# DLRM tower with a compressed interaction network: GpSimd's queue reordered, half blocks in the middle groups, squares by 64-row tiles

## The diff under test

GpSimd's last block of the third step (s % 4 == 2) was made in every even group; now groups 1 to 13 each have half of it (the rows t = 2, 3; VectorE makes t = 0, 1), and the last two groups the whole. GpSimd makes it ahead of the blocks of layer 0. The squares of both pairs are contracted in one burst, from a copy of x0 with its chunks apart, inside the fourth step instead of in layer 0. The five places of rows are given out in a new order. ScalarE takes layer 2 of pair 0 ahead of the next group's first tiles.

```diff
 POOL_STEPS = [
     s for s in range(1, STEPS)
-    if s % 4 in (0, 1) or (s % 4 == 2 and (s // 4) % 2 == 0) or (s % 4 == 3 and s // 4 >= G - 2)
+    if s % 4 in (0, 1) or s // 4 >= G - 2
 ]
+HALF_STEPS = [s for s in range(4, STEPS) if s % 4 == 2 and s // 4 < G - 2]
...
-            n = 4 * g + 2 * p + i
-            return n % HALVES, n // HALVES + (0 if n % HALVES in (0, 2) else 1)
+            n = 4 * g + 2 * i + p
+            return n % HALVES, n // HALVES + (0 if n % HALVES in (0, 1) else 1)
...
+        def chunk_copy(g):
+            first = x0_dram[g % 2, 0]
+            return sq[:], bass.AP(first.tensor, first.offset, [[N, CHUNKS], [ROW, M], [1, N]])
...
                     load_rep(0, p)
+                    if p == 0:
+                        sp.dma_start(*chunk_copy(0)).then_inc(x0_by_chunk, DMA)
...
                 load_half(g, 0, 0)
+                sp.wait_ge(squares_done, g)
+                sp.dma_start(*chunk_copy(g)).then_inc(x0_by_chunk, DMA)
                 load_rep(g, 1)
+                load_half(g, 1, 0)
                 load_half(g, 0, 1)
-                load_half(g, 1, 0)
                 load_half(g, 1, 1)
...
             def last_block(s):
...
+                first = T // 2 if s in HALF_STEPS else 0
...
                 nc.gpsimd.tensor_tensor(
-                    block_at((s, 3, 1)), x0_b[:, at, :, 1],
-                    xk_pool[:, pool_copy(s) % 2].unsqueeze(1).to_broadcast([P, T, N]), ALU.mult,
+                    pool_block_at((s, 3, 1))[:, first:T], x0_b[:, at, first:T, 1],
+                    xk_pool[:, pool_copy(s) % 2].unsqueeze(1).to_broadcast([P, T - first, N]), ALU.mult,
                 ).then_inc(zp_ready, 1)
...
             def iteration(g):
                 lookups = g + 2 < G
-                if g == 0:
-                    last_block(4 * g + 1)
                 if lookups:
                     look_up(g + 2, range(0, 8))
-                if g > 0:
-                    last_block(4 * g + 1)
+                last_block(4 * g + 1)
                 if lookups:
                     look_up(g + 2, range(8, 16))
+                last_block(4 * g + 2)
                 if g + 1 < G:
                     layer0(g + 1, 0)
-                last_block(4 * g + 2)
                 if lookups:
                     look_up(g + 2, range(16, 24))
                 if g + 1 < G:
                     layer0(g + 1, 1)
-                last_block(4 * g + 3)
                 if lookups:
                     look_up(g + 2, range(24, 32))
+                last_block(4 * g + 3)
                 last_block(4 * g + 4)
...
             def layer0(g, p):
...
-                elif g > 0:
-                    pe.wait_ge(taken, 6 * (g - 1) + 5)
-                pe.wait_ge(sq_ready, g + 1)
-                for c in range(2):
-                    nc.tensor.matmul(to[H * c:H * (c + 1)], w_sq[:, 2 * p + c], sq[:], start=True, stop=False)
...
+            def squares(g):
+                pe.wait_ge(sq_ready, g + 1)
+                if g > 0:
+                    pe.wait_ge(taken, 6 * (g - 1) + 5)
+                for c in range(2):
+                    for p in range(PAIRS):
+                        rows = slice(H * p, H * (p + 1))
+                        last = nc.tensor.matmul(
+                            acc[H * c:H * (c + 1), BANK[0][p]], w_sq[rows, c], sq[rows],
+                            start=(p == 1), stop=(p == 0))
+                last.then_inc(squares_done, 1)
...
                 for j in range(4):
                     if (s, j) == (0, 2):
                         layer0(0, 1)
+                    if (s % 4, j) == (3, 1) and g + 1 < G:
+                        squares(g + 1)
...
-                nc.scalar.activation(sq[:], stage[:], ACT.Square).then_inc(sq_ready, 1)
+            def square(g):
+                act.wait_ge(x0_by_chunk, DMA * (g + 1))
+                nc.scalar.activation(sq[:], sq[:], ACT.Square).then_inc(sq_ready, 1)
...
                 if layer == 0:
-                    act.wait_ge(blocks_used, used[g, p, "l0"])
+                    if p == 0:
+                        act.wait_ge(squares_done, g + 1)
+                    else:
+                        act.wait_ge(blocks_used, used[g, 1, "l0"])
...
                 take(g, 1, 0)
+                if g + 1 < G:
+                    square(g + 1)
                 xk_tiles(4 * g + 3)
...
+                take(g, 2, 0)
                 if g + 1 < G:
                     xk_tiles(4 * g + 4)
-                take(g, 2, 0)
...
+                last = T // 2 if (s, j, c) in pool_made else T
                 nc.vector.tensor_tensor(
-                    block_at((s, j, c)), x0_b[:, at, :, c],
-                    xk[:, 2 * arr + c].unsqueeze(1).to_broadcast([P, T, N]), ALU.mult,
+                    block_at((s, j, c))[:, 0:last], x0_b[:, at, 0:last, c],
+                    xk[:, 2 * arr + c].unsqueeze(1).to_broadcast([P, last, N]), ALU.mult,
                 ).then_inc(z_ready, 1)
```

More of the change, by code:

```diff
@@ L66, in build @@
         w0_t = z[:, 0, 0, 0:T * H].rearrange("p (t k) -> p t k", t=T)
-        w_sq = sb("w_sq", [P, CHUNKS, H])
+        w_sq = sb("w_sq", [P, 2, H])
         w_cin = sb("w_cin", [P, 2, KT, H])
@@ L94, in build @@
         x0_in_sbuf = sem("x0_in_sbuf")
+        x0_by_chunk = sem("x0_by_chunk")
         sq_ready = sem("sq_ready")
+        squares_done = sem("squares_done")
         x0_stored = sem("x0_stored")
@@ L142, in build @@
         for g in range(G):
-            for what in ("B", 0, "C", 1, "D", "A"):
+            for what in ("B", "C", 0, 1, "D", "A"):
                 if what in (0, 1):
@@ L147, in build @@
                             pool_made[g + 1, what, "l0", c] = len(pool_made) + 1
-                elif 4 * g + "-BCDA".index(what) in POOL_STEPS:
+                elif 4 * g + "-BCDA".index(what) in POOL_STEPS + HALF_STEPS:
                     pool_made[4 * g + "-BCDA".index(what), 3, 1] = len(pool_made) + 1
@@ L161, in build, with pool_block_at, rows_of @@
         pool_used = [used[b[:-1]] for b in pool_made]
+        COPY_STEPS = sorted(POOL_STEPS + HALF_STEPS)
         def block_at(b):
-            if b in dve_made:
-                return z[:, (dve_made[b] - 1) % ZR]
+            return z[:, (dve_made[b] - 1) % ZR]
+        def pool_block_at(b):
             return zp[:, (pool_made[b] - 1) % PR]
+        def rows_of(b, t):
+            if b not in pool_made or b in dve_made and t < T // 2:
+                return block_at(b)[:, t]
+            return pool_block_at(b)[:, t]
         def half_of(g, p, i):
-            n = 4 * g + 2 * p + i
-            return n % HALVES, n // HALVES + (0 if n % HALVES in (0, 2) else 1)
+            n = 4 * g + 2 * i + p
+            return n % HALVES, n // HALVES + (0 if n % HALVES in (0, 1) else 1)
         def pool_copy(s):
-            return POOL_STEPS.index(s) + 1
+            return COPY_STEPS.index(s) + 1
         def x0_copy(g, copy):
@@ L207, in load_half @@
                 at, loads = half_of(g, p, i)
-                n = 4 * g + 2 * p + i - HALVES
+                n = 4 * g + 2 * i + p - HALVES
                 if n >= 0:
[L211 to L215, removed]
+                    s, j = 4 * (n // 4) + 2 + n % 2, 2 * (n % 4 // 2) + 1
+                    sp.wait_ge(z_ready, z_counts[s, j, 1 if (s, j, 1) in dve_made else 0])
+                    if (s, j, 1) in pool_made:
                         sp.wait_ge(zp_ready, pool_made[s, j, 1])
@@ L241, in front @@
                 if g >= 2:
+                    sp.wait_ge(x0_by_chunk, DMA * (g - 1))
                     for p in range(PAIRS):
@@ L299, in layer0 @@
                     nc.gpsimd.tensor_tensor(
-                        block_at((g, p, "l0", c)), x0_b[:, at, :, c],
+                        pool_block_at((g, p, "l0", c)), x0_b[:, at, :, c],
                         rep[:, p, c].unsqueeze(1).to_broadcast([P, T, N]), ALU.mult,
@@ L304, in last_block @@
             def last_block(s):
-                if s not in POOL_STEPS:
+                if (s, 3, 1) not in pool_made:
                     return
+                first = T // 2 if s in HALF_STEPS else 0
                 at, loads = half_of(s // 4, s % 2, 1)
@@ L353, in transposes @@
                 if g >= 1:
-                    pe.wait_ge(sq_ready, g)
+                    pe.wait_ge(x0_in_sbuf, g)
                 if g >= 3:
@@ L365, in blocks_ready @@
                         pe.wait_ge(z_ready, z_counts[b])
-                    else:
+                    if b in pool_made:
                         pe.wait_ge(zp_ready, pool_made[b])
@@ L373, in layer0 @@
                     pe.wait_ge(xk_ready, 4 * (4 * g - 1) + 4)
-                    if 4 * g - 1 in POOL_STEPS:
+                    if 4 * g - 1 in COPY_STEPS:
                         pe.wait_ge(xk_pool_ready, pool_copy(4 * g - 1))
                     pe.wait_ge(taken, 6 * (g - 1) + 4)
-                elif g > 0:
-                    pe.wait_ge(taken, 6 * (g - 1) + 5)
```

(31 more changed lines are left out.)

## The program it belongs to

```python
e = stack([tbl_f[ids[:, f]] for f in range(32)], axis=1)      # (2048, 32, 16)
x0, xk, outs = e, e, []
for W in (W0, W1, W2):                                        # (32, 32, 64), (32, 64, 64), (32, 64, 64)
    xk = relu(einsum('bmd,bhd,mhk->bkd', x0, xk, W))
    outs.append(xk.sum(axis=2))                               # sum over the coordinates
h = concatenate([concatenate(outs, axis=1), dense_ctx], axis=1)   # (2048, 208)
h = relu(h @ W_top1 + b_top1)                                 # 512
h = relu(h @ W_top2 + b_top2)                                 # 256
y = h @ W_top3                                                # (2048, 1)
```

## Where the time went without the edit

| | |
|---|---|
| median of 3 runs | 1259.13 us |
| profiled execution: its own time, span | 1261.33 us, 1259.5 us |
| busy: TensorE matmul | 1137.7 us (90%) |
| busy: VectorE | 1133.2 us (90%) |
| busy: GpSimd | 949.4 us (75%) |
| busy: ScalarE | 696.4 us (55%) |
| chain of waits: VectorE, TensorE, issue, GpSimd | 34%, 33%, 15%, 11% |
| mean granted TensorE clock | 0.979 of full speed |

### One profiled run, no edit

How to read it: one execution, slowest core, us unless ns; L and a number is a source line. 1 busy time by engine, 2 the same in 40 slices (tenths; PEclk the granted TensorE clock), 3 DMA queues, 4 the chain that set the end, 5 groups by cost and what they waited for, 6 DMA issues and landing times.

```text
span 1259.5 us, 14625 instructions
## 1 busy us (share of the span) xinstructions
PE 1137.7 (90%) x5376; PEld 420.0 (33%) x5376; DVE 1133.2 (90%) x574; ACT 696.4 (55%) x1221; POOL 949.4 (75%) x619
## 2 busy tenths in 40 slices
PE   0277899999999899999999999999999899998897
PEld 0022333333333333333333333333333333333234
DVE  0199799998999899999999999998999989998793
ACT  0055364657557564765566474565646575576461
POOL 7768888888887887888878888788888788826410
PEclk9989899999999999999999999999999999999897
DMA  3445435171544517154453617254361625435000
GB/s 90 159 169 188 138 122 203 41 235 55 188 138 137 187 52 231 49 189 135 145 181 95 227 25 223 86 188 138 92 233 38 217 76 188 138 129 189 1 1 1
DMA packets 64902, 167.36 MB, mean 133 GB/s; under 512 B 14304, under 2 KB 23280, under 8 KB 64832
## 3 DMA queue, kind: packets, MB, share of 16 engines
q1 hardware_dynamic: 47120, 157.74, 34.7%
q0 software_dynamic: 16384, 4.23, 5.7%
q10 hardware_dynamic: 1328, 4.47, 0.9%
HBM read 157.98 MB, written 8.40 MB: 132 GB/s over the span
## 4 chain that ended last, share of the span: by engine, by line
DVE 34%; PE 33%; issue 15%; POOL 11%; ACT 5%; DMA 2%; SPq 1%; ACTq 0%; DVEq 0%; POOLq 0%
DVE z L631 32%; PE acc L414 24%; POOL looked_up L283 5%; PE acc L389 5%; POOL zp L299 3%; POOL zp L311 3%; ACT xk L509 2%; DVE zvec L658 2%; PE stage L435 2%; PE acc L382 1%; DMA x_scratch<-x_t 1%; ACT xk_pool L517 1%; DMA x_b<-x_scratch 1%; ACT zs L525 1%; PE stage L359 0%
## 5 line engine op out<-in xcount | busy, mean ns | idle before, releaser
L631 DVE TENSOR_TENSOR z<-x_b,xk 128x2048 f32<-128x2048 f32 x471 | 1040.7, 2274 | 48.1 <-PE acc L414 45.2
L414 PE MATMUL acc<-z,w_cin 128*64 128x512 f32 x3768 | 910.3, 599 | 50.2 <-POOL zp L311 28.2
L283 POOL DMA_INDIRECT looked_up<-tbl,idx x512 | 489.3, 956 | 148.5 <-issue 143.0
L414 PEld LDWEIGHTS acc<-z,w_cin 128*64 128x64 f32 x3768 | 295.2, 138 | 632.4 <-issue 582.8
L503 ACT ACTIVATE xk<-acc 64x512 f32<-64x512 f32 x256 | 145.9, 570 | 356.0 <-DVE z L631 193.6
L509 ACT ACTIVATE xk<-acc 32x512 f32<-32x512 f32 x512 | 288.8, 564 | 95.6 <-DVE z L631 88.7
L299 POOL TENSOR_TENSOR zp<-x_b,rep 128x2048 f32<-128x2048 f32 x60 | 272.6, 4568 | 70.7 <-issue 48.6
L311 POOL TENSOR_TENSOR zp<-x_b,xk_pool 128x2048 f32<-128x2048 f32 x41 | 187.3, 4568 | 59.7 <-issue 29.4
L414 PE MATMUL acc<-zp,w_cin 128*64 128x512 f32 x328 | 159.3, 632 | 0.0
L525 ACT ACTIVATE zs<-acc 128x512 f32<-128x512 f32 x96 | 104.4, 1124 | 42.2 <-PE acc L414 33.6
L389 PE MATMUL acc<-zp,w_s 128*64 128x512 f32 x480 | 108.1, 592 | 0.0
(11 more groups left out here) (24 smaller groups left out, 199.9 us busy)
## 6 DMA issues: line engine op xcount, KB each, us to landing
x_b<-x_scratch SPq DMA_DIRECT2D x248, 512.0 KB, 6.6
rep<-x_scratch SPq DMA_DIRECT2D x32, 512.0 KB, 7.2
looked_up<-tbl,idx POOLq DMA_INDIRECT x512
x_scratch<-x_t SPq DMA_DIRECT2D x31, 256.0 KB
x_b<-x_scratch ACTq DMA_DIRECT2D x8, 512.0 KB, 12.9
w_cin<-w SPq DMA_DIRECT2D x2, 512.0 KB, 4.7
wt_s<-wt SPq DMA_DIRECT2D x1, 512.0 KB, 6.1
wt_s<-wt SPq DMA_DIRECT2D x1, 256.0 KB, 5.8
```

The lines of the kernel that those rows point to most:

```text
L283: pool.indirect_dma_start(out=looked_up[:, g % 2, m * D:(m + 1) * D], out_offset=None, in_=tables[m], in_offset=bass.IndirectOffsetOnAxis( ...
L414: last = nc.tensor.matmul(to[H * c:H * (c + 1)], w_cin[:, layer - 1, k], block_at((s, j, c))[:, u], start=(k == 0), stop=(k == KT - 1))
L631: nc.vector.tensor_tensor(block_at((s, j, c)), x0_b[:, at, :, c], xk[:, 2 * arr + c].unsqueeze(1).to_broadcast([P, T, N]), ALU.mult,).then ...
```

## Measured

Change in run time: -2.9%.

The changed kernel takes 1223.35 us, the median of 4 runs (1220.46 to 1224.0), against 1257.97 us for the kernel before (the three runs named ahead and a fourth): a ratio of 0.9713 with a 95% interval of 0.9676 to 0.9749.

The account below looks back on a forecast made before the run. VectorE was taken to set the pace mid-kernel, so the gain lay in its idle time, 45.2 us of it ending on TensorE. The sum was 1259 - 22 + 3 = 1240 us, likely between 1229 and 1257.

Parts of the forecast that it names:

- ring waits: VectorE's idle time ending on TensorE using a block of the full ring: 45.2 us, 20 to 25 us taken back.
- the drain: Behind 1100 us: some 13 of the 45.2 us of VectorE's idle time lie there and stay partly.
- The change hardly touches VectorE's own work: VectorE's blocks: half a block less in all, about 1.1 us, taken back by thirteen shorter instructions' fixed cost.
- The equal load of all groups: Third-step blocks: with the half block first and load equal in all groups, TensorE's wait for GpSimd nearly gone.
- The squares "help too": TensorE's squares, 35.3 us or 2.2 us a group: four matmuls side by side instead of two should halve them.
- The start: Ahead of the first rows: the copy by chunks costs 2 to 3 us.
- The way to slower: Fourth-step squares hold TensorE, next tiles wait: VectorE loses 1.5 us in 15 groups, 1281 us; slower by over 0.5%: 0.09.

## Afterwards

### Why the prediction was wrong: ring waits and sums mis-sized

The main cause of the 34.6 us is that GpSimd makes the last block of the third step ahead of the two layer-0 blocks. That was forecast, and it is shown: with this reordering alone the kernel before takes 1236.27 us (against 1261.11 us run beside it, ratio 0.9798), and with it alone undone the changed kernel takes 1244.16 us in place of 1223.35 us. TensorE waited 28.2 us for that kind of block before, 1.2 us with the reordering alone, and not at all in the changed kernel.

**How much idle time comes back: the main term that was mis-sized.** The forecast took back 20 to 25 of the 45.2 us that VectorE waited for a place in its ring, on the ground that the drain behind 1100 us would keep part. The trace after has 0.2 us of these waits left, and 5.6 us of a new one in the drain, for ScalarE's first tiles. So 39.4 us came back. That the drain (the last two groups) keeps part was right: 5.8 of its 13.9 us stay. But the 31.3 us ahead of 1100 us are gone whole. The forecast itself called that wait nearly gone, and then took back 7 to 12 us less than that, without naming what would keep them. The reordering alone already takes the waits between 200 and 1100 us from 23.1 to 2.8 us.

**"The change hardly touches VectorE's own work": wrong.** VectorE's busy time fell by 11.5 us, 1133.2 to 1121.7. The count of blocks was right (half a block less, 13 halves at 1.206 us), but VectorE also adds `zvec` and `zcross`, three small sums a group, which take 0.87 us when nothing is in their way. Over the whole kernel they had been 20.3 us longer than that, and now are 10.8 us longer. The forecast put nothing for them. Such a sum has two inputs in SBUF, and when it starts while GpSimd is making a block it ends only behind it. The test is one edit: in the changed kernel with whole blocks in the even groups (1236.74 us) the sums took 4.63 to 4.67 us in every second group; made by an instruction with one input, at the same place against GpSimd's block, they took 1.27 us and the kernel 1216.82 us. The Trainium skill, page "SBUF — State Buffer", section "Who interferes with whom", says that a VectorE instruction with two SBUF inputs contends with a GpSimd instruction that reads SBUF, that the port pair they share is an exclusive lock, that a VectorE instruction with at most one SBUF input, outside the modes that use two ports, does not contend, and that a `tensor_reduce` on trn2 never does. The traces agree: the sums with two inputs ended 0.78 us behind the block, the reductions at the same place took 1.27 us, and VectorE's products, with one input in PSUM, average 2.27 us beside the same blocks.

**The equal load of all groups: it helped, but not through the ring.** The forecast had it help against the ring waits. With whole blocks in even groups again, the kernel takes 13.4 us more, with ring waits of 0.2 us. The 15.8 us more of long sums are the difference: with halves the sums begin in eight groups when GpSimd's block is almost over and take 1.3 to 1.6 us, in four they take 1.9 to 3.2 us, and in four no block is in flight; with whole blocks they take 4.6 to 4.7 us in seven. The forecast had no part of this: that the halves place the sums so well is luck.

**The squares "help too": wrong.** The change lost time by them. The burst takes 1.0 us of TensorE a group in place of 2.0, but TensorE was waited for because GpSimd was late, not because it was full. With the squares' part alone as before (burst, copy and ScalarE's order), the changed kernel takes 1211.21 us, 12 us less; on the kernel before, the squares' part (with one GpSimd block of the first group moved too) gives 1267.48 us (ratio 1.0042).

**The start: 2 to 3 us forecast, 9.2 us measured.** VectorE's products of the first step began at 73.87 in place of 64.72 us. The row t = 1, issued behind the copy of x0 with its chunks apart, took 14.88 us of the chain from its issue in place of 8.44, and VectorE's product that waits for it began 7.35 us later. Most of the other 1.8 us is the burst of squares, 1.06 us, which now stands in the chain between layer 0 and ScalarE's first tiles. First the chain of waits before, then after; below them VectorE's timeline, before and after, where the second instruction is the one that waits for this row.

```profile
49.15 8.44 DMA x_b<-x_scratch
```

```profile
50.05 14.88 DMA x_b<-x_scratch
```

```profile
54.51 1.22 DVE L642 TENSOR_TENSOR z<-x_b,rep 128x1024 f32<-128x1024 f32 x1 [41.75 <-DMA x_b<-x_scratch]
57.60 1.23 DVE L642 TENSOR_TENSOR z<-x_b,rep 128x1024 f32<-128x1024 f32 x1 [1.87 <-DMA x_b<-x_scratch]
```

```profile
54.98 1.23 DVE L680 TENSOR_TENSOR z<-x_b,rep 128x1024 f32<-128x1024 f32 x1 [42.41 <-DMA x_b<-x_scratch]
64.95 2.36 DVE L680 TENSOR_TENSOR z<-x_b,rep 128x1024 f32<-128x1024 f32 x2 [8.75 <-DMA x_b<-x_scratch]
```

With the squares' part taken out it began at 65.19 us. So the cause lies in the squares' part; the copy was not taken out by itself, and whether its place in the queue or its small pieces count was not tried.

**Put together.** By the spans, 38.2 us were won where 19 were forecast: 17.4 us more of ring waits than the 22 taken, 9.5 us of long sums and 2 us of steady work that the forecast had at nothing, less 6.2 us more at the start than the 3 taken and 3.5 us in the tail behind the last product.

**The way to slower** (the squares in the fourth step hold TensorE, and the next group's tiles come late, 1.5 us in each group) did not come about in the middle: VectorE waits for nothing between 200 and 1100 us. In the drain there is one such wait, 5.6 us for ScalarE's tiles; with the squares as before VectorE waits 4.6 us at the same point for its ring.

Left open: the new places of the rows, ScalarE's new order and GpSimd's moved block of the first group were never changed by themselves. The order alone works without them. The tail's 3.5 us were not looked into.

### What to carry to other kernels

When a slower engine's block is waited for in one stage, look at what stands ahead of it in that engine's queue before making anything faster: two moved lines brought some 22 to 25 us, while halving TensorE's time for the squares brought none. Look beside the waits at how much an instruction's duration varies between groups of equal shape: a minimum of 0.273 and a maximum of 3.668 us for the same small sum was a hidden wait for GpSimd. Where small VectorE sums meet GpSimd's long blocks, try them with one SBUF input, by a reduction over two summands that lie in one tile for instance: here it brought 19 to 20 us.

### What the runs showed of the hardware

- A VectorE `tensor_tensor` with both inputs in SBUF, started while GpSimd ran a `tensor_tensor` of 4.57 us, ended behind it: three of 64x128 took up to 4.67 us in place of 0.88 (5.68 us once, in the kernel before with the squares' part). A `tensor_reduce` of the same result took 1.27 us whether a block was in flight or not.
- GpSimd's blocks were not made longer by it: 4.57 us on average with and without such a sum.
- It also goes the other way round. While VectorE made two products with both inputs in SBUF (2.24 us each, from 73.52 in the kernel before), two of GpSimd's lookups took 2.47 and 1.88 us in place of 0.94, each ending 0.8 to 0.9 us behind a product; the kernel after shows the same at 82.67, with 3.04 and 1.90 us.
- After 9.74 us of waiting TensorE's granted clock was 0.50, its lower level of 1.2 GHz, for 4 us.
- Eight records of 64-row, 64-column matmuls with 512 columns took 1.02 us in the chain, where four records with all 128 rows took 1.01 us: so the row tiles ran side by side, as far as this time tells.
